# A two-layer cross-attention and FFN kernel: low parts one step later, keys spread through DRAM, maxima rows on another queue, shorter turns, and a reordered beginning

## What was changed

- In layer 0, `make_low` runs one step later on VectorE, between the two `maxima` halves instead of at the step's end.
- `spread_k` runs on VectorE for chunks 0 to 3 only. The spread operands of chunks 2 and 3 are stored whole to a DRAM scratch; for chunks 4 to 8 a DMA writes the new keys on that scratch's diagonal (128 KB) and another loads the whole operand (512 KB) into `KD`.
- The maxima rows are issued on ScalarE's queue, after the third `probs`.
- `M` is bf16 and is turned by a bf16 matmul with the identity; `turn_out` multiplies by the 72 used columns of the identity instead of transposing 128.
- The loads of `x` are split: chunks 0 and 1 first on SyncE's queue, three on ScalarE's during the beginning, three at steps 3, 5 and 9. Statistics of later batches come later. Zeroing of `QDW`, the second `KP` row, the bias products (step 2 to steps -6 and -5) and the first `store_q` move. The first stretch of idle matmuls (`WARM_START`) goes from 10 to 26.

The diff, cut to its core, with the indentation reduced:

```diff
 identb = packedb[:, 0:P]
+used_rows = identf.rearrange("p (c j v) -> p c j v", j=2, v=HV)[:, :, :, 0:VW]
...
+def kd_diagonal(scratch):
...
+  return bass.AP(tensor=scratch.tensor, offset=scratch.offset,
+         ap=[[DK * HG * CT + CT, NG * HG], [HG * CT, DK], [1, CT]])
...
+def kd_whole(scratch):
...
+  return bass.AP(tensor=scratch.tensor, offset=scratch.offset,
+         ap=[[KD_GROUP, NG], [HG * CT, R], [1, HG * CT]])
...
 K_PIECE, V_PIECE, XT_PIECE, Q_PIECE = range(4)
+BY_DMA = 4
+KD_GROUP = HG * (DK * HG * CT + CT)
...
 LEAD = 11
-WARM_START, WARM_FILL, WARM_FFN, WARM_DOWN, WARM_L1, WARM_MOE = 10, 3, 5, 7, 9, 5
+WARM_START, WARM_FILL, WARM_FFN, WARM_DOWN, WARM_L1, WARM_MOE = 26, 3, 5, 7, 9, 5
...
   for b in range(nb if first else 0):
-    stats_step.setdefault(b - (12 if b < 2 * CB + 2 else LEAD), []).append(b)
+    stats_step.setdefault(b - 12 if b < 2 * CB else max(b - LEAD, (b - 2 * CB) // 2), []).append(b)
...
+  X_BY_ACT, X_BY_SP = (-9, -7, -5), (3, 5, 9)
...
+  def load_x(eng, n):
+    eng.dma_start(X[:, CB * n:CB * (n + 1), :],
+           x[CB * n:CB * (n + 1)].rearrange("b s d -> s b d")).then_inc(x_in[n], 16)
...
     OT = osb("OT", [P, 2, 2 * S])
-    M = osb("M", [P, 2, H])
+    M = osb("M", [P, 2, H], BF16)
...
       spread, last_root = sem("k_spread"), sem("last_root")
+      diag_in = [sem(f"k_diagonal_loaded{u}") for u in range(2)]
+      diag_out = sem("k_diagonal_stored")
...
+    def spread_done(eng, c):
...
+      if c < BY_DMA:
+        eng.wait_ge(spread, c + 1)
+      else:
+        eng.wait_ge(diag_in[c % 2], 16 * ((c - BY_DMA) // 2 + 1))
...
-        def store_maxima(b):
-          u, tok = q_slot(b // CB), slice(b % CB * S, (b % CB + 1) * S)
-          sp.wait_ge(m_kept, b + 1)
-          sp.dma_start(QD[u][MROW:MROW + 1, :, :, tok].rearrange("p g h t -> p (g h) t"),
-                MT[:, b % 2, :]).then_inc(m_in[b % 2], 16)
+        def store_spread(c):
...
+          sp.wait_ge(spread, c + 1)
+          sp.dma_start(kd_whole(kd_scratch[c % 2]), KD[:, c % 2, :, :]).then_inc(diag_out, 16)
...
+        def store_diagonal(c):
...
+          sp.wait_ge(kept, order[c, K_PIECE] + 1)
+          sp.wait_ge(diag_out, 16 * (c - 2))
+          if c - 2 >= BY_DMA:
+            spread_done(sp, c - 2)
+          sp.dma_start(kd_diagonal(kd_scratch[c % 2]), HL[:, c % 2, k_hi, :]).then_inc(diag_out, 16)
...
+        def load_spread(c):
...
+          sp.wait_ge(diag_out, 16 * (c - 1))
+          sp.wait_ge(s_mm, 2 * (c - 1) * CB)
+          sp.dma_start(KD[:, c % 2, :, :], kd_whole(kd_scratch[c % 2])).then_inc(diag_in[c % 2], 16)
         if first:
-          for n in range(NC):
-            sp.dma_start(X[:, CB * n:CB * (n + 1), :],
-                  x[CB * n:CB * (n + 1)].rearrange("b s d -> s b d")).then_inc(x_in[n], 16)
-            if n < 2:
-              load_ctx(n)
+          for n in range(2):
+            load_x(sp, n)
+            load_ctx(n)
...
             if first and c < chunks:
+              if s == (4 * c - 1 if c else -3):
+                store_q(c)
...
                 load_k(c)
-              if s == 4 * c - 1:
-                store_q(c)
...
             load_q(0)
-          if alive(s - 1):
-            store_maxima(s - 1)
+          if first and s in X_BY_SP:
+            load_x(sp, 2 + len(X_BY_ACT) + X_BY_SP.index(s))
+          for c in range(2, chunks + 1 if first else 0):
+            if c < BY_DMA and s == 4 * c:
+              store_spread(c)
+            if c >= BY_DMA and s == 4 * c - 4:
+              store_diagonal(c)
+            if c >= BY_DMA and s == 4 * c - 3:
+              load_spread(c)
...
           sp.wait_ge(prob_in[u], 16 * (NPROB * (chunks // 2) + 1))
+          spread_done(sp, chunks)
...
             if s == -3:
+              pool.wait_ge(xn0, 2)
+              nc.gpsimd.memset(KP[1][MROW:MROW + 1, :, :], MSCALE).then_inc(rows_set[1], 1)
+              pool.wait_ge(rows_set[1], 1)
...
             pe.wait_ge(kept, order[c, Q_PIECE] + 1)
-            pe.wait_ge(spread, c + 1)
+            spread_done(pe, c)
...
             pe.wait_ge(kept, order[1, V_PIECE] + 1)
-          nc.tensor.transpose(bank[6][0:H, 0:S], M[:, b % 2, :], identf).then_inc(m_turned, 1)
+          if first and b == 0:
+            pe.wait_ge(clips_in, 16 * len(clip_loads))
+          nc.tensor.matmul(bank[6][0:H, 0:S], M[:, b % 2, :], identb, start=True,
+                  stop=True).then_inc(m_turned, 1)
...
           for half in range(2):
-            ins = nc.tensor.transpose(bank[6][:, half * S:(half + 1) * S],
-                         OT[:, b % 2, half * S:(half + 1) * S], identf)
+            ins = nc.tensor.matmul(bank[6][:, half * NP * VW:(half + 1) * NP * VW],
+                       OT[:, b % 2, half * S:(half + 1) * S], used_rows,
+                       start=True, stop=True)
...
             scores(s, 0)
+          if first and s == 0:
...
+            pe.wait_ge(biases_made, 1)
...
             ffn_weights_tensor(pe)
-          if first and s == 2:
+          if first and s == -6:
...
                 act.wait_ge(stored_k[u], 48 * (c // 2))
-                act.wait_ge(spread, c - 1)
+                spread_done(act, c - 2)
...
+        def store_maxima(b):
+          u, tok = q_slot(b // CB), slice(b % CB * S, (b % CB + 1) * S)
+          act.wait_ge(m_kept, b + 1)
+          if first and b in (0, CB):
+            act.wait_ge(zeroed[u], 1)
+          act.dma_start(QD[u][MROW:MROW + 1, :, :, tok].rearrange("p g h t -> p (g h) t"),
+                 MT[:, b % 2, :]).then_inc(m_in[b % 2], 16)
...
           t_, o = s - TL, s - TL - 1
-          if first and s == -5:
+          if first and s in X_BY_ACT:
+            load_x(act, 2 + X_BY_ACT.index(s))
+          if first and s == START:
...
             keep_maxima(s - 1)
+          if alive(s - 1):
+            store_maxima(s - 1)
...
             keep_piece(c, p)
-          if first and s == 2:
+          if first and s == -5:
...
           wait(dve, of_turned, b - 1)
-          out = bank[6][:, 0:2 * S].rearrange("p (h v) -> p h v", v=HV)
+          out = bank[6][:, 0:H * VW].rearrange("p (h v) -> p h v", v=VW)
...
             maxima(s, 0)
+          for c, p in at_step.get(s - 1, []) if s > 0 else []:
+            if (c, p) in low_order:
+              make_low(c, p)
...
             begin_root(MV1, 0, FINAL, final_root)
-          for c in range(chunks + 1 if first else 0):
-            if s == (4 * c - 4 if c > 1 else (-8, TL)[c]):
+          for c in range(BY_DMA if first else 0):
+            if s == (4 * c - 2 if c > 1 else (-8, TL)[c]):
               spread_k(c)
-          for c, p in at_step.get(s, []):
+          for c, p in at_step.get(s, []) if s < 0 else []:
...
 packed_loads = [(packed[:, :], consts["packed"]), (bor[:, :, :], w["bo"])]
-later_loads = [(packedb[:, :], consts["packedb"]), (GW[:, :], w["gate_w"]),
+later_loads = [(packedb[:, P:], consts["packedb"][:, P:]), (GW[:, :], w["gate_w"]),
...
 clip_loads = [(clips[:, n:n + 1], w[name].partition_broadcast(P)) for n, name in enumerate(("clip_x", "clip_down"))]
+clip_loads.append((identb, consts["packedb"][:, 0:P]))
...
   own_power(pool, root)
-  pool.wait_ge(root, 2)
-  nc.gpsimd.memset(KP[1][MROW:MROW + 1, :, :], MSCALE).then_inc(rows_set[1], 1)
-  pool.wait_ge(rows_set[1], 1)
...
             for u in range(2)] for n in "kq")
+kd_scratch = [nc.dram_tensor(f"kd_scratch{u}", [NG * HG * (DK * HG + 1), CT], F16, kind="Internal").ap() for u in range(2)]
```

## The program it belongs to

```python
# x, ctx: (32, 128, 128)
def xattn(q, k, v):            # layer 0; layer 1 has a mask and fewer biases
    qh = (q @ Wq.T + bq).reshape(b, s, 16, 8).transpose(0, 2, 1, 3)
    kh, vh = ...               # the same from the context
    attn = softmax(qh @ kh^T / sqrt(8))
    return (attn @ vh).transpose(0, 2, 1, 3).reshape(b, s, 128) @ Wo.T + bo
x = x + xattn(layernorm(x), ctx, ctx)
x = x + quantised_ffn(layernorm(x))      # scale from max(abs) over all of x
x = x + masked_xattn(layernorm(x), ctx, ctx)
x = x + mixture_of_16_experts(layernorm(x))
```

## The kernel as it stood

| engine | busy us | share of the span | busy in 10 to 20 us | in 60 to 70 us | in 110 to 120 us |
|---|---|---|---|---|---|
| TensorE (PE) | 270.7 | 86% | 7.20 | 9.85 | 9.33 |
| VectorE (DVE) | 240.4 | 76% | 7.54 | 8.97 | 9.29 |
| ScalarE (ACT) | 190.1 | 60% | 4.10 | 7.96 | 7.42 |
| GpSimd (POOL) | 145.2 | 46% | 2.98 | 8.74 | 1.28 |
| granted TensorE clock | | | 0.68 | 1.00 | 1.00 |
| GB/s of the core's DMA | 77 mean | | 222 | 100 | 171 |

### Its profile

How to read it: one execution, slowest core, us unless ns; L and a number is a source line. 1 busy time by engine, 2 the same in 40 slices (tenths; PEclk the granted TensorE clock), 3 DMA queues, 4 the chain that set the end, 5 groups by cost and what they waited for, 6 DMA issues and landing times. The chain is left out here.

```text
span 315.8 us, 6721 instructions; the slowest of 8 cores (308.8 to 315.8 us)
## 1 busy us (share of the span) xinstructions
PE 270.7 (86%) x2308; PEld 152.8 (48%) x2308; DVE 240.4 (76%) x571; ACT 190.1 (60%) x397; POOL 145.2 (46%) x195
## 2 busy tenths in 40 slices
PE   5588899999988999999988937867489898999996
PEld 5455355656545556465544525322374356643332
DVE  0788788989989799898897982799757724777663
ACT  1172577786775777777766725999102573546543
POOL 8346764990879808946050511455331001007661
PEclk9699699999999899999999995799789999999999
DMA  6865616437285062652400100000001100000000
GB/s 146 229 183 141 179 53 220 128 89 204 86 247 133 6 182 70 227 136 65 137 4 6 50 0 0 0 0 2 2 1 50 51 3 2 2 0 0 0 4 33
DMA packets 24420, 24.26 MB, mean 77 GB/s; under 512 B 3665, under 2 KB 22418, under 8 KB 24002
## 3 DMA queue, kind: packets, MB, share of 16 engines
q1 hardware_dynamic: 23280, 19.62, 22.3%
q0 software_dynamic: 528, 3.34, 3.1%
q10 hardware_dynamic: 578, 0.86, 1.0%
HBM read 16.33 MB, written 7.34 MB: 75 GB/s over the span
## 5 line engine op out<-in xcount | busy, mean ns | idle before, releaser
L822 DVE TENSOR_REDUCE M<-PS 128x8 f32<-128x1024 f32 x72 | 87.4, 1219 | 7.9 <-PE PS L532 6.1
L711 ACT ACTIVATE PT<-PS 128x512 f32<-128x512 f32 x144 | 82.5, 602 | 13.1 <-PE PS L551 12.4
L551 PE MATMUL PS<-QDW,KPB 97*128 97x512 f16 x144 | 55.4, 394 | 2.7 <-DMA QDW<-MT 2.0
L575 PE MATMUL PS<-PT,VR 128*25 128x128 f32 x1152 | 39.8, 280 | 0.0
L575 PEld LDWEIGHTS PS<-PT,VR 128*25 128x25 f32 x1152 | 29.4, 105 | 7.5 <-issue 4.0
L532 PE MATMUL PS<-KD,HL 32*128 32x512 f16 x144 | 28.9, 393 | 2.8 <-DVE KD L801 1.0
L982 PE MATMUL PS<-onesf 128*128 128x128 f32 x164 | 28.5, 324 | 2.0 <-DVE onesf L970 1.1
L722 ACT COPY OT<-PS 128x256 f32<-128x256 f32 x36 | 13.4, 372 | 24.4 <-PE PS L575 24.4
L1443 POOL TENSOR_TENSOR HLE<-HE,HH 128x512 f16<-128x512 f32 x15 | 17.3, 1156 | 23.1 <-ACT HH L1559 23.0
L409 POOL TENSOR_TENSOR NWT<-MV,CONST 128x4 f32<-128x4 f32 x14 | 2.9, 206 | 52.6 <-DVE MV L784 26.3
L982 PEld LDWEIGHTS PS<-onesf 128*128 128x128 f32 x164 | 24.8, 230 | 4.5 <-issue 3.3
(11 more groups left out here) (222 smaller groups left out, 597.0 us busy)
## 6 DMA issues: line engine op xcount, KB each, us to landing
k_scratch<-HL SPq DMA_DIRECT2D x27, 128.0 KB, 2.6
KPB<-k_scratch SPq DMA_DIRECT2D x9, 384.0 KB
q_scratch<-HL SPq DMA_DIRECT2D x27, 128.0 KB, 2.9
QDW<-q_scratch SPq DMA_DIRECT2D x36, 96.0 KB
w_raw<-in_w POOLq DMA_DIRECT2D x3, 1024.0 KB, 6.4
CX<-in_ctxT SPq DMA_DIRECT2D x9, 256.0 KB, 3.4
X<-in_x SPq DMA_DIRECT2D x8, 256.0 KB, 7.1
packed<-in_packed ACTq DMA_DIRECT2D x1, 581.0 KB
```

Of the source, the lines that this page charges most:

```text
L551: nc.tensor.matmul(bank[2 + g % 2], KP[u][0:MROW + 1, g, tok], QD[u][0:MROW + 1, g, :, tok], start=first, stop=True).then_inc(st_mm, 1)
L575: ins = nc.tensor.matmul(bank[4][32 * c:32 * c + VS, half * S:(half + 1) * S], values[:, start:start + VS], PT[:, b % 2, n // HG, n % HG * ...
L711: nc.scalar.activation(PT[:, b % 2, g, :], bank[2 + g % 2], ACT.Exp, scale=SCALE).then_inc(exped, 1)
L822: nc.vector.tensor_reduce(M[:, b % 2, 2 * HG * half:2 * HG * (half + 1)], PS[:, at:at + 1024].rearrange("p (h t) -> p h t", t=S), AX.X, AL ...
```

## A guess before measuring

Layer 0's loop was taken as bound by VectorE and TensorE together; of about 9.5 us from both, 6.5 were counted. 316.15 - 6.5 - 2.5 - 2 (beginning) - 0.5 (layer 1) = 304.7, said as 305 us, range 298 to 313.

## Measured

Run time went up by 6.2%.

The changed kernel took 336.24 us (median of 5 runs, 334.67 to 338.07) against 316.17 us for the kernel before on the same chip: 1.062 times as long, with a 95% interval of 1.0587 to 1.0654, so 20 us slower where 11 us faster were forecast.

What follows compares the result with a forecast made beforehand.

Steps and rivals of the forecast that it cites:

- Added are 4.3 MB of DMA traffic: The added spread-key transfers through DRAM; listed as added traffic, with no time for them in the sum.
- The strongest way to the other side: Layer 0: ScalarE, 0.57 us more per batch, holds each step, costing 18 us against 11.5 gained: 322 us; slower by over 0.2%: 0.09.
- The VectorE term: Layer 0: 7.0 us of spreads and most of the low part's 7.1 us wait go, up to 14 us.
- The TensorE term: Layer 0: turning 72 columns instead of 128 saves 5.5 us, the bf16 turn 4 us, over 32 batches.
- The bf16 turn of the maxima: TensorE, layer 0: estimated at half of its 270 ns, saving 4 us over 32 batches.
- The beginning: Before the pipeline is full: 2.5 us from the first product's context wait and lowered clock, 2 us from earlier maxima rows.
- layer 1: The second layer: perhaps 0.5 us gained from the shorter turns.

## Looking back

### Why the prediction was wrong

**The main cause.** The change lets chunks 4 to 8 (a chunk is four batches) fetch their spread keys from DRAM, and it wrote each whole transfer of 512 KB as one DMA whose slowest dimension has four entries (the four groups of heads). In the trace the 16 DMA engines were busy for a share of 0.25 while one ran nearly alone, with 52 to 90 GB/s. The store of chunk 3 took so long that SyncE's queue stood for 10.4 us on core 0, and the load of the next context and the load of the keys stood behind it. TensorE waited for both before batch 16, and for the keys again before batch 24: these two steps took 15.2 and 9.9 us where both had taken 4.9. From issue to the scores that waited, the loads took 9.2 to 14.5 us. With each whole transfer cut into four DMAs of 32 partitions, the same bytes, the kernel took 319.7 us instead of 336.2 us: 16.6 of the 20 us lost (each against the kernel before on its own chip, 2.5 us slower instead of 20). With no transfer of spread keys through DRAM at all, and VectorE spreading every chunk at its old step again, it took 316.7 us. That the form of the transfers and not their bytes made most of the cost is shown by these two runs; whether one DMA with rows as its slowest dimension would do as well was not measured.

The Trainium skill, page "DMA: Bandwidth & Descriptors", section "Why a DMA increments its semaphore by 16 and not by 1", says that the number of engines of a DMA is the largest one up to 16 that divides the slowest dimension of both patterns. This case's trace agrees, with a share of 0.25 to 0.26 where such a transfer ran nearly alone: the slowest dimensions were four groups in DRAM and 128 partitions in `KD`.

**The step of the prediction that failed.** It said "Added are 4.3 MB of DMA traffic" and put that at nothing without a reason. The sum held only what was taken off engines and waits. The time of one whole transfer, against the three steps of 4.3 us that the load has, was never asked for, though the diff shows the pattern; the runs put it at 16.6 us of the kernel's time, for the form alone. The strongest way to the other side was sought on ScalarE, whose added DMA issue might hold each step. That did not happen: with it the undisturbed steps became shorter, 12.9 instead of 13.8 us for three.

**A second, smaller loss: 3.7 us.** The change moved VectorE's spread of chunks 2 and 3 two steps later, where GpSimd normalises and adds the bias. Chunk 3's four instructions then took 3.72 us instead of 1.12 us, and the steps at batches 10 and 11 took 7.4 and 5.8 us instead of 4.4. Moved back, with the transfers cut, the kernel went from 319.7 to 316.0 us. Without the move back, one core whose spread happened to run ahead of GpSimd's work needed 1.11 us for it, and 4.8 and 4.3 us for the two steps. The prediction had not asked what GpSimd does in the new steps. The Trainium skill, page "SBUF — State Buffer", section "Who interferes with whom", says that a `tensor_scalar` of VectorE can run in modes that use a pair of ports which it shares with GpSimd, and that the engine that issues first then holds the pair for its whole instruction while the other waits. The 3.72 us against 1.12 us agree that the two collide; no run here tells in which mode VectorE ran or whether it was the ports.

**The VectorE term was right in kind.** The prediction took 14 us off VectorE: 7.0 us of spreads and the 7.1 us that low parts waited. Both went (the wait is 0.0 us after), and the three steps from batch 12 to 15 fell from 13.8 to 12.9 us on the median core, 0.3 us a step. By that step, an estimate over 32 batches is 10 us, more than the 6.5 us counted, but it holds only where no transfer or GpSimd step disturbs. A part of it does not need the transfers: with every chunk spread on VectorE at its old step, batches 10 to 31 took 94.6 us on the median core, and 97.6 before the change.

**The TensorE term had the wrong sign for the larger part.** Turning 72 columns was put at 56/128 of its time saved, 5.5 us. But the transposes of before were two instructions of 0.38 us together, and the f32 matmuls with the cut identity are four, 0.56 us together at the full granted clock: 5.8 us more over 32 batches, not 5.5 us less. The bf16 turn of the maxima, put at half, shows 0.22 instead of 0.27 us. These are read from the traces alone; what the longer turn costs was not run.

**The beginning gained 3.2 us of the 4.5 us counted**, to batch 4 on the median core (37.3 to 34.1 us). The lowered clock that the prediction saw there did go on most cores: before the change six of the eight ran from 14 to 25 us at a mean granted clock of 0.50 to 0.69, after it two, at 0.53 and 0.55. But on these two, one of them the slowest core of this execution, it fell to 0.50 (1.2 GHz of the two levels 1.2 and 2.4). Core 6 after (columns: stretch, its us, busy us of PE, PEld, DVE, ACT and POOL, granted clock, share of the DMA engines, GB/s):

```profile
10.00:12.00 2.00, 0.84 (x8) 0.65 (x6) 0.66 (x4) 1.30 (x2) 1.03 (x1) 1.00 0.24 75
12.00:14.00 2.00, 0.66 (x4) 0.42 (x4) 2.00 (x7) 0.30 (x1) 0.00 (x0) 1.00 0.74 213
14.00:16.00 2.00, 1.67 (x2) 0.72 (x3) 1.88 (x9) 0.28 (x1) 0.00 (x0) 0.62 0.39 115
16.00:18.00 2.00, 2.00 (x7) 1.34 (x5) 1.44 (x5) 0.69 (x1) 0.00 (x0) 0.50 0.21 60
```

TensorE had been busy for 0.84 us of 10 to 12 us and 0.66 us of 12 to 14 us before that, with a 2.2 us wait for the normalised x. On these two cores VectorE had waited longest for the load of x: 6.6 and 6.7 us, against 4.4 to 5.9 us on the others. From batch 0 to batch 1 this core needed 6.7 us; core 5, whose clock stayed at 1.00, needed 4.0 us. Batch 4 came at 38.0 us on it, no earlier than before. Since the metric is the slowest core, the gain of the others did not count in this execution.

**What stays open.** With the transfers cut and the spread moved back, batch 15 to 16 still took 8.6 us on the median core. The traces show what TensorE waits for there: the next context, 1.7 to 3.6 us on all eight cores, and the keys for at most 1.9 us, on four of them. Before the change that context was issued 4.3 to 4.9 us ahead of a 1 MB load of the experts' weights and landed in about 3 us; in this run it was issued 0.7 to 2.4 us behind that load and took 5.5 to 8.4 us. That the two contend is argued from this; no run moved one of them. From batch 31 to the end the median core took 151.6 us after the change and 150.0 before, where 0.5 us less had been counted for layer 1; the other runs show 150.9 to 151.9, and the cause was not looked for.

### What to carry to other kernels

Before work is moved from an engine to a DMA, price the transfer as written: how many entries the slowest dimension has on both sides, the time that follows, and what waits behind it in the same queue, against the steps it has. Here exchanging each 4-group transfer for four 32-row ones gave back 16.6 us of 336.2 us. An operation that moves to another step must also be checked against what the other engines do in that step, and a gain that the median core shows counts only if the slowest core has it too.

### What the runs showed of the hardware that was not expected

- A DMA of 512 KB with four groups outermost kept the 16 DMA engines busy for a share of 0.25, at 52 to 90 GB/s for all traffic of the core, and another transfer of the same queue came late behind it: the 256 KB context issued 1.1 to 1.3 us after the store of chunk 2 landed 10.5 to 12.2 us after its issue on the eight cores, and 3.7 to 5.0 us after it when the store was cut into four DMAs.
- An f32 matmul against 72 columns of the identity took two instructions where the f32 transpose of 128 columns took one: 0.56 us against 0.38 us for the two halves of a batch.
- Four f16 `tensor_scalar` instructions of VectorE took 1.12 us away from GpSimd's normalising and 3.72 us beside its f32 `tensor_tensor` instructions on 128x512.
